# Attention with a gated feed-forward: every loop over pairs of heads written out

**Profiler page.** How to read it: one execution, slowest core, us unless ns; L and a number is a source line. 1 busy time by engine, 2 the same in 40 slices (tenths; PEclk the granted TensorE clock), 3 DMA queues, 4 the chain that set the end, 5 groups by cost and what they waited for, 6 DMA issues and landing times.

```text
span 2070.2 us, 36354 instructions
## 1 busy us (share of the span) xinstructions
PE 1989.5 (96%) x10831; PEld 1709.1 (83%) x10831; DVE 1501.2 (73%) x3395; ACT 1277.6 (62%) x2976; POOL 454.8 (22%) x281
## 2 busy tenths in 40 slices
PE   7999999999899999999899999999899999999997
PEld 6788788888788888888778888888788888888886
DVE  7777877777777766776767777667676777776686
ACT  3776656567565666665556656666565566566663
POOL 2111111111541111111153111111125211111113
PEclk9999999999999999999999999999999999999998
DMA  5554454343754434444365444344335544443433
GB/s 166 161 160 125 122 158 118 111 127 98 214 146 116 119 115 123 129 129 117 90 198 143 122 114 119 116 122 129 105 111 167 153 121 123 114 118 117 122 106 102
DMA packets 214971, 267.35 MB, mean 129 GB/s; under 512 B 14544, under 2 KB 177920, under 8 KB 214912
## 3 DMA queue, kind: packets, MB, share of 16 engines
q1 hardware_dynamic: 210432, 252.00, 42.9%
q0 software_dynamic: 4480, 14.68, 2.1%
HBM read 175.01 MB, written 91.62 MB: 129 GB/s over the span
## 4 chain that ended last, share of the span: by engine, by line
PE 75%; DVE 13%; issue 5%; ACT 5%; DMA 1%; DVEq 0%; SPq 0%; ACTq 0%
PE q_ps L340 10%; PE q_ps L342 9%; PE q_ps L341 9%; PE k_ps L340 5%; PE k_ps L341 5%; PE k_ps L342 5%; PE o_ps L340 4%; PE o_ps L342 4%; PE o_ps L341 4%; DVE quant_v L984 3%; PE z_ps L340 3%; PE z_ps L342 3%; PE z_ps L341 3%; PE scores_ps L340 2%; PE scores_ps L342 2%
## 5 line engine op out<-in xcount | busy, mean ns | idle before, releaser
L630 ACT ACTIVATE probs<-probs,least 128x128 f32<-128x128 f32 (+3 forms) x512 | 282.3, 553 | 358.8 <-DVE least L1052 357.3
L340 PE MATMUL q_ps<-wv_hi,xT_hi 128*128 128x256 f32 x1024 | 300.6, 294 | 2.1 <-DVE q_lo L853 1.6
L342 PE MATMUL q_ps<-wv_hi,xT_lo 128*128 128x256 f32 x1024 | 290.0, 283 | 0.0
L341 PE MATMUL q_ps<-wv_lo,xT_hi 128*128 128x256 f32 x1024 | 289.9, 283 | 0.0
L708 POOL TENSOR_TENSOR wqk_lo<-raw_qk,wqk_hi 128x1024 fp32r<-128x1024 f32 x64 | 170.0, 2656 | 534.3 <-ACT wqk_hi L543 534.3
L708 POOL TENSOR_TENSOR wo_lo<-raw_qk,wo_hi 128x1024 fp32r<-128x1024 f32 x32 | 78.2, 2445 | 928.2 <-ACT wo_hi L551 928.2
L1017 DVE TENSOR_TENSOR pT_lo<-turned,pT_hi 128x512 fp32r<-128x512 f32 x254 | 200.5, 822 | 72.1 <-ACT pT_hi L612 72.1
L646 ACT ACTIVATE probs<-probs,rowinv 128x128 f32<-128x128 f32 (+3 forms) x512 | 245.0, 555 | 0.0
L1052 DVE CUSTOM_DVE_ANT_0 probs<-scores_ps,mask 128x128 f32<-128x128 f32 (+3 forms) x512 | 222.0, 486 | 17.5 <-issue 14.4
L1037 DVE STREAM_TRANSPOSE turned<-probs 128x128 f32<-128x128 f32 x762 | 233.6, 367 | 0.0
L340 PE MATMUL q_ps<-xT_hi,wqk_hi 128*128 128x512 f32 x512 | 215.4, 421 | 4.2 <-DVE v_lo L859 4.2
(11 more groups left out here) (128 smaller groups left out, 4599.3 us busy)
## 6 DMA issues: line engine op xcount, KB each, us to landing
turned_rows<-turned SPq DMA_DIRECT2D x127, 640.0 KB, 3.0
turned<-turned_rows SPq DMA_DIRECT2D x508, 160.0 KB, 3.4
raw_qk<-in_L_attn_W_Q_dram SPq DMA_DIRECT2D x64, 256.0 KB, 3.9
raw_qk<-in_L_attn_W_K_dram SPq DMA_DIRECT2D x64, 256.0 KB, 4.3
raw_v<-in_L_attn_W_V_dram SPq DMA_DIRECT2D x32, 512.0 KB, 5.1
raw_qk<-in_L_attn_W_O_dram SPq DMA_DIRECT2D x32, 512.0 KB, 4.9
xn<-in_L_attn_x_dram SPq DMA_DIRECT2D x8, 1024.0 KB, 9.6
xres<-in_L_attn_x_dram POOLq DMA_DIRECT2D x28, 256.0 KB, 3.6
```

Of the source, the lines that this page charges most:

```text
L340: nc.tensor.matmul(ps, left_hi, right_hi, start=first, stop=False, skip_group_check=True)
L341: nc.tensor.matmul(ps, left_hi, right_lo, start=False, stop=False, skip_group_check=True)
L342: return nc.tensor.matmul(ps, left_lo, right_hi, start=False, stop=last, skip_group_check=True)
L630: e = nc.scalar.activation(probs[:, cols], probs[:, cols], ACT.Exp, bias=least[:, i:i + 1], scale=-1.0, accum_out=rowsum[:, i:i + 1])
```

**Old kernel.**

| | before |
|---|---|
| time, median of 3 runs | 2073.4 us (2070.44 to 2074.57) |
| the profiled execution's own time | 2071.78 us |
| its span, first to last instruction | 2070.2 us |
| TensorE matmul busy | 1989.5 us (96%), 10831 instructions |
| VectorE busy | 1501.2 us (73%), 3395 instructions |
| ScalarE busy | 1277.6 us (62%), 2976 instructions |
| GpSimd busy | 454.8 us (22%), 281 instructions |
| instruction queues (q8 and q14) | 0.36 and 0.30 MB |

**Reference program.**

```python
xn = layernorm(x)                                  # x: 8 batches x 512 tokens x 512
q, k, v = (einsum('bpd,hde->bphe', xn, W) + b for W, b in (Q, K, V))   # 16 heads of 128
attn = softmax(where(causal, q k^T / sqrt(128), -1e5))
s = einsum('bqhe,hed->bqd', attn v, W_O) + b_O
g = silu(ffn(xn))                                  # both operands rounded to fp8, 512 x 512, bias
out = x + s * g
```

**Patch.** Python loops take the place of the hardware loops, so each of the 32 pairs is emitted for itself on each engine, with constants where registers stood. The order of the operations on each engine and the values waited for are the same.

```diff
             for n in range(FFN_PAIR + 1):
                 pair(n, early=True)
-            with eng.Fori(FFN_PAIR + 1, HP - 1) as n:
+            for n in range(FFN_PAIR + 1, HP - 1):
                 pair(n, twice=True)
-            with eng.Fori(0, GROUPS - 1) as group:
-                pair(eng.snap(group * HP + (HP - 1)), next_group=eng.snap(group + 1))
-                with eng.Fori(0, HP - 1) as m:
-                    pair(eng.snap(group * HP + HP + m))
+            for group in range(GROUPS - 1):
+                pair(group * HP + HP - 1, next_group=group + 1)
+                for n in range(group * HP + HP, group * HP + 2 * HP - 1):
+                    pair(n)
             pair(PAIRS - 1, last=True)
...
-            with sp.Fori(FFN_PAIR + 1, HP - 1) as n:
-                pair(n)
-            with sp.Fori(0, GROUPS - 2) as group:
-                pair(sp.snap(group * HP + (HP - 1)), next_group=sp.snap(group + 1))
-                with sp.Fori(0, HP - 1) as m:
-                    pair(sp.snap(group * HP + HP + m))
-            pair(PAIRS - 1 - HP, next_group=GROUPS - 1)
-            with sp.Fori(PAIRS - HP, PAIRS - 2) as n:
-                pair(n)
-            pair(PAIRS - 2)
+            for n in range(FFN_PAIR + 1, PAIRS - 1):
+                pair(n, next_group=(n + 1) // HP if n % HP == HP - 1 else None)
             pair(PAIRS - 1, last=True)
...
-            with pool.Fori(0, FFN_PAIR) as n:
-                pair(n)
-            pair(FFN_PAIR)
-            with pool.Fori(FFN_PAIR + 1, HP - 1) as n:
-                pair(n)
-            with pool.Fori(0, GROUPS - 1) as group:
-                pair(pool.snap(group * HP + (HP - 1)), group=group)
-                pair(pool.snap(group * HP + HP), done_group=group)
-                with pool.Fori(1, HP - 1) as m:
-                    pair(pool.snap(group * HP + HP + m))
+            for n in range(PAIRS - 1):
+                pair(n, group=n // HP if n % HP == HP - 1 else None,
+                     done_group=n // HP - 1 if n % HP == 0 and n > 0 else None)
             pair(PAIRS - 1, last=True, group=GROUPS - 1)
```

More of the change, by code:

```diff
@@ L295, in pair @@
                         for b in range(GB):
-                            start = TILES - TT if isinstance(next_group, int) else sp.snap(next_group * GT + GT + b * TT)
-                            if b == 1 or not isinstance(next_group, int):
-                                load_x(b, start)
+                            if next_group < GROUPS - 1:
+                                load_x(b, next_group * GT + GT + b * TT)
+                            elif b == 1:
+                                load_x(b, TILES - TT)
             load_qk(0, 0)
```

**After the run.** Run time went down by 1.1%.

| | before | after |
|---|---|---|
| time, median of 4 runs each | 2071.92 us (2069.73 to 2074.57) | 2050.55 us (2046.48 to 2052.52) |
| ratio after / before, 95% interval | | 0.9894 [0.9873, 0.9915] |
| the profiled execution's own time | 2071.78 us | 2051.65 us |
| its span | 2070.2 us | 2049.9 us |
| TensorE matmul busy | 1989.5 us (10831 matmuls) | 1978.4 us (97%; the trace has 10799, 32 records are missing) |

The kernel is faster by 21.4 us, about 1%.

What follows compares the result with a forecast made beforehand. TensorE was taken to bound the kernel wherever the loops run. From 2073.4 us, 12.9 us for VectorE's two jumps and 1.5 us for TensorE's clock were subtracted, giving 2059 us, range 2050 to 2070.

Steps and rivals of the forecast that it cites:

- TensorE bounds the steady pairs and nothing is gained there.: Inside the loops TensorE is full, so removing registers, branches and computed waits gains zero in the steady pairs.
- Two jumps on VectorE, 12.9 us of waiting on TensorE.: Where the group loop turns, VectorE's two code-fetching jumps make TensorE's z product wait 6.7 and 6.2 us; writing out saves 12.9.
- 1.5 us back from TensorE's clock.: Round the two group crossings TensorE's clock is 0.92 and 0.94; shorter gaps give back perhaps 1 to 2 us.
- The token transposes' wait for the accumulator, where the group turns, stays.: In the first stretch round a group crossing, this 5.1 us wait is a dependence, so the change leaves it.
- The way to the other side, 7 us for every new pair of straight code, 2228 us.: Each of 24 newly written-out pairs pays one 7 us fetch stall, about 2228 us; slower was given 0.09.

**Why the prediction was right in its cause and too small in two terms.**

The forecast was 2059 us, 14.4 us less than the 2073.4 us that the first three runs of the kernel before gave; measured were 2050.55 us against 2071.92 by four runs, 21.4 us less. The main cause of the measured 21.4 us is VectorE's jump back to the head of the outer loop over groups of batches, which is taken twice and had to fetch its code each time. With only that loop written out, on that one engine, the kernel took 2054.72 us against 2071.47: 16.8 us of the gain. With everything written out but VectorE's stream it took 2070.07 us, 1.4 us less.

- *TensorE bounds the steady pairs and nothing is gained there.* This step failed, by 4 us. It was argued from TensorE's busy share, 60.63 of 61 us, but that share could not show it: after the change it is 60.61 in the same stretch, and the pairs are shorter. The starts of the pairs show that each steady one became 0.16 us shorter on average, 4.0 us over 25 pairs. Once in a pair TensorE's feed-forward matmul waits for a tile that VectorE quantises, and the chain to it runs over z on ScalarE and VectorE; on each of them an address was worked out in a register between the end of the wait and the work (about 0.08 and 0.12 us). With VectorE and ScalarE alone written out the kernel took 2050.52 us, all of the gain, and 4.2 us less than with VectorE's group loop alone; with all engines but VectorE written out a steady pair became 0.07 us shorter. That it is these two address instructions, and not other register work of the two engines, is read from the chain; no run took them out alone. That the registers of TensorE itself cost nothing was right: its loops can stay.
- *Two jumps on VectorE, 12.9 us of waiting on TensorE.* Right in the cause and nearly in the size: 7.06 + 6.54 = 13.6 us, from the end of the matmul before the wait to the end of the one behind it. The cause was a guess from idle time with no release named, and is now shown: with 16 idle instructions put on VectorE ahead of its outer loop and nothing else changed, the stall at each jump fell from two gaps (4.15 and 3.49 us at the first jump, 4.87 and 2.28 at the second) to one (3.95 and 4.34 us), and the kernel gained 4.4 us.
- *1.5 us back from TensorE's clock.* Too small. The 46 matmuls behind the first one after each wait cost 1.7 and 2.1 us more than after the change, 3.7 us together before they are rounded, because TensorE had been idle for over 6 us and came back at 1.2 GHz: 0.43 us for a matmul that takes 0.23. With another 0.4 us of smaller differences in those two pairs the term is 4.2 us. The second slow stretch at each turn of the group, behind the transposes' wait, stays: the granted clock is still 0.94 in 991 to 1052 us, against 0.92.
- *The token transposes' wait for the accumulator, where the group turns, stays.* Right: 5.1 us before, 4.8 after.
- *The way to the other side, 7 us for every new pair of straight code, 2228 us.* It did not happen. The queue that carries VectorE's code moved 73 packets in place of 37, and no pair shows a stall: behind the fourth none is more than 0.15 us longer than before.

The sum was 12.9 + 1.5 = 14.4 us; the traces have 13.6 + 4.2 + 4.0 = 21.8, and 1.5 us lost again at the two ends of the kernel.

The Trainium skill, on the page "Runtime: NRT & Kernel Launch", section "Instruction fetch mechanics", says that fetching ahead is sequential, and that "A taken branch whose target isn't in the current 2-page window forces a DMA fetch of the target page before execution can continue — an ifetch stall." The trace agrees for VectorE's outer loop: 4.15 and 3.49 us at one jump.

**What to carry to other kernels.**

Most of what the loops cost here was at one back edge, that of VectorE's outer loop of about 405 instructions; the jump of its inner loop of 197 fetched nothing, and ScalarE's outer loop of 314 began again 0.25 us after its jump. So look for an idle stretch ahead of the first instruction of the body that nothing released, and for instruction packets at the same time. Write out that loop on that engine alone; the other loops could stay here. Then look for register work between a wait and the operation that it holds, on chains that the bounding engine waits for, and judge it by the period of the loop, not by that engine's busy share.

**What the runs showed of the hardware.**

Packets of instructions are not of one size here: queue q8 moves 16 KB packets (0.36 MB in 22) and q14 8 KB ones (0.30 MB in 37). q8 grew to 1.41 MB only in the two kernels that have TensorE, SyncE and GpSimd written out, and stayed at 0.36 MB with VectorE and ScalarE written out. Of the three TensorE has by far the most instructions (10831 matmuls, GpSimd 281 instructions), so it is taken for TensorE's. From 620 to 1990 us the kernel before, with two jumps of TensorE to the same outer head, shows no packet of it:

```profile
q1 hardware_dynamic: 137328, 162.43, 42.2%
q0 software_dynamic: 2560, 8.39, 1.8%
q14 instruction: 14, 0.11, 0.0%
```

TensorE kept its whole outer loop, and VectorE did not keep its own, about 405 instructions by the trace, though it kept the inner one of 197. The Trainium skill, on the page "Runtime: NRT & Kernel Launch", section "Instruction fetch mechanics", gives TensorE's instruction memory as 128 KiB (2048 instructions) and that of most other engines as 32 KiB (512); the order of the two agrees with this. VectorE's 405 would fit into 512, and its jump missed all the same, so the size alone does not settle it. The same section gives 16 KiB as the block; for q14 the trace has packets of 8 KB, and the measurement decides.
